# Setup of a two-layer convolution kernel: weights scaled in place and transposed, layer 1's selection placed between the weight groups, batch-norm factors for all channel tiles at once

### What does this kernel compute?

```python
def cbs(x, w, p, pad): return silu(bn_eval(conv2d(x, w, pad), p))
# layer 0, x is (8, 512, 32, 32)
x0 = gn(x)
t = cbs(x0, cv1_w, cv1_bn, 0)                    # 1x1, 512 -> 512
ys = [t[:, :256], t[:, 256:]]
for i in range(2):
    z = cbs(ys[-1], m_cv1_w[i], m_cv1_bn[i], 1)  # 3x3, 256 -> 256
    z = bot_attention(z, m_qkv_w[i], m_rw[i], m_rh[i])   # r = rw + rh is added to k
    z = silu(bn_eval(conv2d(z, m_cv2_w[i], 0), m_cv2_bn[i]))
    ys.append(ys[-1] + z)
x = x + cbs(concatenate(ys, axis=1), cv2_w, cv2_bn, 0)
# layer 1, on gn(x): a 1x1 convolution whose weights are selected by S and T
s, t = argmax(softmax(S, 1), 1), argmax(softmax(T, 1), 1)
s_gain, t_gain = softmax(S, 1)[arange, s], softmax(T, 1)[arange, t]
w_eff = conv * t_gain[:, None] * (t[:, None] == s[None, :])
p = argsort(t, stable=True)
x = x + conv2d(gn(x) * s_gain, w_eff)[:, p[p]]
```

### What does the change do?

GpSimd no longer fills a diagonal but multiplies the staged weights themselves by the row's factor; TensorE then transposes each block against the identity. For the two groups whose taps are summed, the scaled first taps are negated in place. The scaling of a group is planned two groups ahead of its banks. The first group's weights are the first load of the kernel. Layer 1's selection is cut into steps that stand between the groups, and one of its three mask products goes to GpSimd. Batch-norm tables are joined on GpSimd, and the factors of all 16 channel tiles are computed at once, as are the four position operands. The borders are cleared on GpSimd; the first 1x1 convolution waits on the last group's banks alone, and the 3x3 convolution on the borders.

```diff
         def setup_plan():
+            plan("w_load", 0)
+            plan("table_load")
+            plan("w_load", 1)
+            plan("w_load", 2)
+            plan("x_load", 0)
+            plan("other_load")
             plan("constants")
-            plan("x_load", 0)
-            for g in range(3):
-                plan("w_load", g)
             plan_group_scale(0)
-            plan("layer1_rows")
+            plan("l1_keys")
+            plan_group_scale(1)
+            plan("l1_row", 0)
             for g in range(len(GROUPS)):
-                if g + 1 < len(GROUPS):
-                    plan_group_scale(g + 1)
                 plan_group_banks(g)
+                if g + 2 < len(GROUPS):
+                    plan_group_scale(g + 2)
                 if g + 3 < len(GROUPS):
                     plan("w_load", g + 3)
+                if g < 2:
+                    plan("l1_row", g + 1)
                 if g == 1:
+                    plan("l1_ranks")
                     plan("gn_stats", 0, 0)
                     plan_gn(0, 0, "gn_mean")
                 if g == 2:
                     plan_gn(0, 0, "gn_var")
                     for t in range(CT):
                         plan("norm", 0, 0, t, wide_ring.take(("dve_lo", ("norm", 0, 0, t))))
-            plan("layer1_product")
+                    plan("l1_masks")
+                if 3 <= g < 3 + CT:
+                    plan("l1_rows", g - 3)
+                if g == 4:
+                    plan("bn_tables")
+                if g == 7:
+                    plan("l1_weights")
+                if g == 8:
+                    plan("r_operands")
             plan("bn_factors")
-            plan("r_operands")
             plan("setup_end")
 
...
@@ -801,9 +819,7 @@
                     name, at, rows, cols, taps = GROUPS[g]
                     src = stage[g % 3][:, 0:rows * cols * taps].rearrange("p (m c t) -> p m c t", m=rows, t=taps)
                     once(got_stage[g % 3], g)
-                    once(pool_small, "diag", g)
-                    if (name, at[0]) == ("c3", 0):
-                        once(pool_small, "tap_sums", g)
+                    once(pool_small, "scaled", g)
                     until_free(use)
                     n = 0
                     for m in range(m0, m0 + ms):
@@ -814,29 +830,31 @@
                                 w = src[:, m, cols, 3 * dy + 2 * unit_at] if unit_at < 2 else tap_sums[:, g % 2, unit_at - 2, cols, dy]
                             else:
                                 w = src[:, m, q // taps * P:(q // taps + 1) * P, q % taps]
-                            ins = e.matmul(setup_bank(use.slot)[:, n * P:(n + 1) * P], w,
-                                           diag[:, g % 3, m + (by_plane and unit_at == 0), :], start=True, stop=True)
+                            ins = e.transpose(setup_bank(use.slot)[:, n * P:(n + 1) * P], w, ident[:, :])
                             n += 1
                     ins.then_inc(*u_full.up("w", g, k))
...
+                elif kind == "l1_row":
+                    r, = a
+                    e.wait_ge(*dve_small.at("l1_diag", r))
+                    once(pool_small, "ones")
+                    for t in range(CT):
+                        ins = e.matmul(ps_o[:, 0, t * P:(t + 1) * P], ones, row_diag[:, t, :], start=True, stop=True)
+                    ins.then_inc(*o_full.up("l1_row", r))
+                elif kind == "l1_rows":
+                    m, = a
+                    once(pool_small, "l1_masked")
+                    once(dve_small, "gn_mean", 0, 0)
+                    if m:
+                        e.wait_ge(*dve_small.at("l1_wf", m - 1))
+                    for t in range(CT):
+                        ins = e.matmul(ps_o[:, 0, :], one_hot[:, t, m * P:(m + 1) * P], wl[:, t, :], start=t == 0, stop=t == CT - 1)
+                    ins.then_inc(*o_full.up("l1_rows", m))
+                elif kind == "l1_weights":
                     e.wait_ge(*act_cast.at("one_hot", CT - 1))
+                    e.wait_ge(*dve_small.at("l1_split", CT - 1))
+                    once(dve_small, "gn_var", 0, 0)
                     for c in range(CT):
                         for j in range(2):
-                            e.wait_ge(*dve_small.at("l1_split", CT - 1))
...
-                    for b in range(NB):
-                        for t in range(HT):
-                            e.wait_ge(*dve_small.at("r_parts", b, t))
-                            once(dve_small, "ident16")
-                            e.transpose(ps_o[:, 1, :].bitcast(F16)[:, 0:P], r_parts[:, :, :].rearrange("p a b -> p (a b)"),
-                                        ident16[:, :]).then_inc(*o_full.up("r", b, t))
+                    e.wait_ge(*dve_small.at("r_parts"))
+                    once(dve_small, "ident16")
+                    for t in range(NB * HT):
+                        ins = e.transpose(ps_o[:, 1, :].bitcast(F16)[:, t * P:(t + 1) * P], r_parts[:, t, :, :].rearrange("p a b -> p (a b)"), ident16[:, :])
+                    ins.then_inc(*o_full.up("r"))
                 elif kind == "setup_end":
-                    e.wait_ge(*dve_small.at("setup"))
-                    e.wait_ge(*pool_small.at("setup"))
+                    for k in range(len(banks_of(GROUPS[-1]))):
+                        once(act_cast, "w", len(GROUPS) - 1, k)
+                        once(dve_lo, "w", len(GROUPS) - 1, k)
...
+            def row_to_diag(r):
+                col = (sm[:, 5, 1, :], sm[:, 4, 0, :], sm[:, 3, 0, :])[r]
+                for t in range(CT):
+                    ins = e.tensor_scalar(row_diag[:, t, :], ident[:, :], col[:, t:t + 1], None, ALU.mult)
+                ins.then_inc(*dve_small.up("l1_diag", r))
...
-                    for r, (col, dst) in enumerate(((sm[:, 5, 1, :], k_row), (sm[:, 4, 0, :], s_row), (sm[:, 3, 0, :], g_row))):
-                        for t in range(CT):
-                            ins = e.tensor_scalar(row_diag[:, t, :], ident[:, :], col[:, t:t + 1], None, ALU.mult)
-                        ins.then_inc(*dve_small.up("l1_diag", r))
-                        e.wait_ge(*o_full.at("l1_row", r))
-                        small(e.tensor_copy(dst, ps_o[:, 0, :]))
+                    row_to_diag(0)
+                elif kind == "l1_row":
+                    r, = a
+                    e.wait_ge(*o_full.at("l1_row", r))
+                    small(e.tensor_copy((k_row, s_row, g_row)[r], ps_o[:, 0, :]))
+                    if r < 2:
+                        row_to_diag(r + 1)
...
                         small(e.tensor_scalar(cmp_, s_row, sm[:, 4, 1, t:t + 1], sm[:, 3, 1, t:t + 1], ALU.is_equal, ALU.mult))
-                        small(e.tensor_tensor(cmp_, cmp_, g_row, ALU.mult))
-                        e.tensor_tensor(wl[:, t, :], wl[:, t, :], cmp_, ALU.mult).then_inc(*dve_small.up("l1_masked", t))
+                        e.tensor_tensor(mask[:, t, :], cmp_, g_row, ALU.mult).then_inc(*dve_small.up("l1_mask", t))
...
+                elif kind == "bn_tables":
+                    t, raw = bn_tmp, bn_raw
+                    e.wait_ge(*pool_small.at("bn_raw"))
+                    e.tensor_scalar(t[:, 0, :], raw[:, 3, :], BN_EPS, None, ALU.add).then_inc(*dve_small.up("bn_var"))
+                    e.wait_ge(*pool_small.at("bn_rstd"))
+                    small(e.tensor_tensor(t[:, 2, :], t[:, 1, :], raw[:, 0, :], ALU.mult))
+                    small(e.tensor_tensor(t[:, 3, :], t[:, 2, :], raw[:, 2, :], ALU.mult))
+                    small(e.tensor_tensor(t[:, 0, :], raw[:, 1, :], t[:, 3, :], ALU.subtract))
+                elif kind == "bn_factors":
+                    t, end = bn_tmp, NORMS["cv2"][0]
+                    small(e.tensor_tensor(t[:, 1, :], t[:, 2, :], units, ALU.mult))
+                    e.tensor_scalar(par_t[:, :, 0], t[:, 1, :], 0.5 / WS, None, ALU.mult)
+                    e.tensor_scalar(par_t[:, :, 1], t[:, 0, :], 0.5, None, ALU.mult)
+                    for tiles, out_scale in ((slice(0, end), ACTIVATION_SCALE), (slice(end, NORM_TILES), 1.0)):
+                        e.tensor_scalar(par_y[:, tiles, 0], t[:, 1, tiles], 0.5 * out_scale / WS, None, ALU.mult)
+                        e.tensor_scalar(par_y[:, tiles, 1], t[:, 0, tiles], 0.5 * out_scale, None, ALU.mult)
...
-                    for b in range(NB):
-                        for t in range(HT):
-                            small(e.reciprocal(r_scale[:, b, t:t + 1], qkv_unit[:, b, 2 + t:3 + t]))
-                            small(e.tensor_scalar(rwh[:, b, t, :], rwh[:, b, t, :], r_scale[:, b, t:t + 1], WS / R_UNIT, ALU.mult, ALU.mult))
-                            small(e.tensor_copy(r_parts[:, 0, :], rwh[:, b, t, :]))
-                            e.tensor_tensor(r_parts[:, 1, :], rwh[:, b, t, :], r_parts[:, 0, :], ALU.subtract).then_inc(*dve_small.up("r_parts", b, t))
-                            e.wait_ge(*o_full.at("r", b, t))
```

(134 more changed lines are left out.)

81 lines of the change are left out of this document (25 added, 56 removed).

### Where does the old version spend its time?

The page is one execution under the profiler, slowest core; times in us unless marked ns, Lnnn a source line. Parts: engine busy times, 40 slices in busy tenths (PEclk is TensorE's granted clock), DMA queues, the critical chain, the costliest instruction groups (busy, mean ns, idle before and its releaser), DMA issues.

```text
span 3302.1 us, 62928 instructions
## 1 busy us (share of the span) xinstructions
PE 2951.3 (89%) x27780; PEld 1628.3 (49%) x27780; DVE 1950.7 (59%) x2679; ACT 1719.1 (52%) x2148; POOL 1126.3 (34%) x807
## 2 busy tenths in 40 slices
PE   3658999989998999989999899989999899999997
PEld 3525544544545545555445445455455454455453
DVE  5646565665657645665656656576565646566463
ACT  1224655374743737355553738337463656538372
POOL 1213541152511544135411525114431445015151
PEclk8879999999999999999999999999999999999998
DMA  4200010100002010100101000020001001010001
GB/s 140 90 26 30 2 39 27 52 30 25 16 26 80 2 39 11 67 30 2 39 27 52 30 39 2 26 80 2 39 14 64 30 1 40 27 55 2 1 8 45
DMA packets 35905, 112.01 MB, mean 34 GB/s; under 512 B 12976, under 2 KB 15024, under 8 KB 32944
## 3 DMA queue, kind: packets, MB, share of 16 engines
q1 hardware_dynamic: 35632, 107.98, 9.0%
HBM read 85.69 MB, written 22.28 MB: 33 GB/s over the span
## 4 chain that ended last, share of the span: by engine, by line
PE 67%; DVE 14%; ACT 10%; issue 4%; POOL 3%; DMA 1%; SPq 0%; POOLq 0%; DVEq 0%; ACTq 0%
PE ps_u L781 36%; PE ps_u L948 11%; PE ps_u L795 5%; DVE row_max L1375 4%; PE ps_o L969 4%; PE ps_u L922 3%; PE ps_o L970 3%; PE ps_o L971 3%; ACT ps_u L1131 2%; ACT wide L1131 2%; DVE wide L1152 1%; DVE probs L1385 1%; POOL y_rest L1495 1%; DVE o_nat L1395 1%; PE ps_u L817 1%
## 5 line engine op out<-in xcount | busy, mean ns | idle before, releaser
L1375 DVE TENSOR_REDUCE row_max<-ps_u 128x2 f32<-128x1024 f32 x512 | 616.6, 1221 | 228.6 <-PE ps_u L922 228.4
L1517 POOL TENSOR_TENSOR probs<-wide,probs 128x1024 f16<-128x1024 f32 x256 | 544.9, 2131 | 167.8 <-ACT probs L1135 157.2
L948 PE MATMUL ps_u<-qk 64*128 64x512 f16 x3072 | 422.5, 381 | 72.3 <-DVE probs L1385 35.2
L969 PEld LDWEIGHTS ps_o<-v_ext,probs 128*128 128x128 f16 x4096 | 374.9, 96 | 170.3 <-issue 139.3
L1152 DVE SCALAR_TENSOR_TENSOR wide<-wide 128x512 f32<-128x512 f32 x256 | 180.9, 709 | 433.7 <-ACT wide L1015 376.5
L969 PE MATMUL ps_o<-v_ext,probs 128*128 128x65 f16 x4096 | 431.7, 193 | 0.9
L970 PE MATMUL ps_o<-v_ext,probs 128*128 128x64 f16 x4096 | 429.1, 195 | 0.0
L971 PE MATMUL ps_o<-v_ext,probs 128*128 128x65 f16 x4096 | 426.4, 191 | 0.0
L781 PE MATMUL ps_u<-y_pad,w_c 128*128 128x512 f16 x1728 | 394.1, 383 | 0.0
L970 PEld LDWEIGHTS ps_o<-v_ext,probs 128*128 128x128 f16 x4096 | 380.5, 97 | 4.3
L971 PEld LDWEIGHTS ps_o<-v_ext,probs 128*128 128x128 f16 x4096 | 381.5, 99 | 0.0
(11 more groups left out here) (215 smaller groups left out, 4606.2 us busy)
## 6 DMA issues: line engine op xcount, KB each, us to landing
w_c<-w_c_dram SPq DMA_DIRECT2D x7, 3072.0 KB, 10.1
w_c<-w_c_dram SPq DMA_DIRECT2D x8, 2304.0 KB, 9.2
xn<-in_x_dram SPq DMA_DIRECT2D x32, 512.0 KB, 5.7
o_nat<-in_x_dram SPq DMA_DIRECT2D x64, 256.0 KB, 2.8
out_dram<-qk SPq DMA_DIRECT2D x32, 512.0 KB, 2.6
w_c_dram<-w_c SPq DMA_DIRECT2D x1, 3072.0 KB, 9.8
qk<-in_L_conv_m_cv_w_dram SPq DMA_DIRECT2D x2, 1152.0 KB, 7.1
probs<-in_L_conv_m_cv_w_dram SPq DMA_DIRECT2D x2, 1152.0 KB, 11.4
```

The costliest lines, as they stand in the source:

```text
L948: ins = e.matmul(ps_u[:, use.slot + q, :], lhsT, rhs, start=k == 0, stop=k == 3)
L969: e.matmul(o, p_part(s, 0)[:, cols], v_ext[:, jt, h, 0:HD + 1], start=first, stop=False)
L1375: e.reduce_max(row_max[:, g % 2, :, it, half], ps_u[:, use.slot:use.slot + 2, :], axis=AX.X).then_inc(*dve_max.up(i, b, g, half, it))
L1517: e.tensor_tensor(p_part(s, 1), wide[:, w.slot, :], p_part(s, 0), ALU.subtract).then_inc(*pool_lo.up("p", i, b, s))
```

### What were the times without the change?

| | before |
|---|---|
| median of three runs | 3306.73 us |
| the profiled execution's own time | 3303.84 us |
| its span | 3302.1 us |
| TensorE busy | 2951.3 us (89%) |
| VectorE busy | 1950.7 us (59%) |
| ScalarE busy | 1719.1 us (52%) |
| GpSimd busy | 1126.3 us (34%) |
| mean granted TensorE clock | 0.971 |

### What happened to the run time?

Run time went down by 1.3%.

The changed kernel takes 3260.43 us (median of four runs, 3256.70 to 3262.52) against 3304.36 us: a ratio of 0.9865, 95% interval 0.9847 to 0.9882. Run again beside a later kernel it took 3259.45 us. The profiled execution took 3261.79 us with a span of 3260.0 us, 42.1 us less than before.

What follows compares the result with a forecast made beforehand. The prediction took the setup before the first 1x1 product (204.38 us) to be bound by a chain, not one engine. Terms -9, -20, -8, -18 and +10 us make -45 us: 3262 us, range 3241 to 3281 us.

Steps and rivals of the forecast that it cites:

- The first weights ahead of all else: Start of the setup: the load's last 9.29 us are on the chain; loading the first weights first gives -9 us.
- Transposes for products with a diagonal: Weight groups in the setup: where the chain was TensorE's, transposes in place of diagonal products give an estimated -20 us.
- GpSimd's scaling: Weight groups: scaling 2,304 columns, about 3.8 us a group, mostly hides, but GroupNorm's factor and normalisation queue behind it: +10 us.
- A bank did become VectorE's to set: Weight groups: a bank of four blocks should be bound by VectorE's 684 ns and no longer by TensorE.
- Layer 1's products between the groups: Four row products and splits, 147.14 us to about 168 us, move between groups; TensorE's part hides, VectorE's stays: -8 us.
- The end: Last 23.2 us of setup, 181.14 us to 204.38 us, shrink to about 5 us: -18 us.
- The wait for GroupNorm's factor: Setup: GroupNorm's factor and its normalisation queue behind GpSimd's scaling, counted within that +10 us.
- The rival outcome: Setup: ten scalings, 3.4 us more each, and the GroupNorm wait cancel end and load; about 3315 us, no own chance.

### Why was the prediction right, and where its terms were not?

The prediction was 3262 us and the kernel takes 3260.43 us; the forecast sum was -45 us and the start of the first 1x1 product moved by -43.91 us. The main cause is that the first weights arrive earlier and that the serial work behind the last weight group is gone. With the diagonals and the two pieces of layer 1's selection both put back, so that of the large parts only the new order of loads and the new end are left, the first product starts at 170.66 us and the kernel takes 3270.43 us: loads and end, with the small parts that stay beside them, give 33.72 us of the 43.91 us. The transposes, GpSimd's scaling and the interleaved selection together give the other 10.19 us. The sum came out right with terms of other sizes. That their errors cancel, a load term of about half of what it measured against a transpose term half as large again as its own, is luck.

- **The first weights ahead of all else, forecast -9 us: about half of what it gave.** VectorE's first maximum over weights starts at 6.35 us instead of 23.19 us. With the old order of loads put back alone it starts 17.6 us later, the first product 19.94 us later, and the kernel takes 3276.70 us. Of the 19.94 us, 3.40 us go to a lower granted clock of TensorE at the end of the setup in that profile (0.63 instead of 0.85, 26.59 us instead of 23.19 us for the same work); about 16.5 us are the load's. The forecast took the load's own 9.29 us from the chain. In the profile before, that load starts at 13.80 us, behind the issues of the small tables, layer 1's weights and the image in the same queue. This time goes too: the load's piece of the chain now begins at 0.79 us and lasts 5.46 us.
- **Transposes for products with a diagonal, forecast -20 us, and GpSimd's scaling, forecast +10 us: both mis-sized by a third to a half, their sum nearly right.** With diagonals and unscaled weights put back alone the first product starts 7.24 us later, which answers to the -10 us of both terms; 4.74 us of it arise behind layer 1's weight products, where the last two groups stand. With the scaling left out the start comes 5.75 us earlier, so the scaling costs 5.75 us and the transposes by themselves give about 13 us (7.24 + 5.75, an estimate that leaves the filling of diagonals out). A bank did become VectorE's to set, as forecast: VectorE's idle time ahead of the 3x3 weights' subtractions fell from 8.5 us to 0.1 us, and it is 8.1 us with the diagonals back alone. But this did not follow from the numbers that the forecast gave for it: four transposes of 273 ns are 1.09 us, more than the 684 ns of a subtraction. They overlap, which the forecast did not say: four banks (sixteen transposes) took 1.95 us at a granted clock of 1.00 and 3.65 us at 0.50, and at 0.50 TensorE still set a bank. As to the scaling, what was too dear was the price of a scaling. From 1704 ns for 1024 columns in the normalisation, the forecast made 3.8 us for 2,304 columns; the measured means are 2.19 us and 2.24 us. The normalisation multiplies and adds by two factors per row, the scaling multiplies by one and adds a constant zero; no run separates the two forms.
- **Layer 1's products between the groups, forecast -8 us: right in size.** With the selection in two pieces again the first product starts 6.63 us later and the kernel takes 3268.98 us. With the diagonals back as well the interleaving is worth only 2.95 us (170.66 us against 167.71 us).
- **The end, forecast -18 us: right.** With the old end put back alone the start is 16.62 us later and the time 3275.42 us. The end did not shrink to about 5 us as forecast but to 0.57 us between the last subtraction and the first product (22.98 us with the old end); 5.79 us came back as work and waits between the groups.
- **What no term held: VectorE held up by GpSimd.** In the changed kernel the 128x128 products with the identity take 642 ns on average where they took 282 ns, and the 128x512 comparisons 1543 ns where they took 482 ns. That is 8.6 us over these 16 instructions, all in VectorE's serial work; how much of it reached the first product no run measures as a whole. Moving only the position pattern to GpSimd's idle start brought four of these products from 2.90 us down to 0.87 us and the first product 2.81 us forward. So a GpSimd instruction beside them was the cause in that place. The Trainium skill (SBUF — State Buffer, "Who interferes with whom") says that VectorE and GpSimd share a port pair under an exclusive lock, that a VectorE instruction in a two-port mode, or with two SBUF inputs beside a GpSimd instruction that reads SBUF, contends for it, and that the second to issue fully blocks. The traces agree, down to instructions of 2 columns, 1.98 us beside a tap sum and 0.16 us otherwise; in which mode a VectorE instruction ran, no trace here shows.
- **The wait for GroupNorm's factor** grew as the forecast feared, from 4.03 us to 10.27 us. But with GroupNorm planned ahead of the fifth group's scaling, layer 1's first row product starts 13.13 us earlier, its weight products 6.34 us and the first 1x1 product only 2.95 us. TensorE then idles for 7.45 us ahead of the fifth group's transposes, whose scaling now comes later, and the last 3.39 us go to a lower granted clock in that profile (0.63 instead of 0.85).

The four parts undone one at a time cost 19.94 + 7.24 + 6.63 + 16.62 = 50.43 us, more than the 43.91 us that they gave together. The surplus is not overlap, for then the single costs would add up to less. It shows that parts help each other: added to loads and end alone, the transposes with their scaling bring 3.56 us (170.66 us to 167.10 us) and the interleaving 2.95 us, but both together 10.19 us. That is 3.68 us of the surplus. The 3.40 us of lower clock in the run with the old order of loads are about the rest.

The rival outcome, ten scalings one after another on the chain, did not come about: of ten scalings of 1.9 us to 2.8 us, 23.5 us in all, 5.75 us reached the first product. That the scaling is planned two groups ahead is the likely reason; no run plans it nearer to its group.

One difference stays open. With the diagonals back the first product starts 7.24 us later, the first 3x3 product 5.6 us later (338.7 us against 333.1 us), and the span is only 2.1 us longer. Part of it is TensorE's clock: the first sixty pieces of the 1x1 products take 13.12 us at a granted clock of 1.00 there and 14.81 us at 0.88 in the changed kernel, whose first ones run at 634 ns instead of 379 ns. The remaining 3.5 us are within what the runs of one kernel differ by (spans of 3254.9 us to 3260.7 us).

### What carries over to other kernels?

In a setup that is one chain over five engines, read when a load starts as well as how long it lasts: the issues queued ahead of it are part of its price. Price a GpSimd operation with its effect on VectorE's instructions beside it, and put GpSimd's independent work where VectorE idles. Moving a step earlier in a common list delays every engine that has to wait at it: the position operands planned ahead of layer 1's weight products cost 7.33 us of the start (155.37 us against 148.04 us), while GroupNorm, the position pattern, the weight products and the second half of the batch-norm tables, reordered together, brought the kernel from 3259.45 us to 3248.22 us on one chip. And look at the granted clock before a difference of a few microseconds is put down to an edit: here 3.4 us of two of the starts was the clock of the profiled execution.

### What did the runs show of the hardware?

In several places VectorE instructions with two inputs in SBUF, and tensor-scalar ones on several columns, were held until the GpSimd instruction beside them ended, even when they work on 2 to 6 columns (1.98 us and 1.88 us instead of 0.16 us and 0.17 us). Others kept their time beside GpSimd in the same trace: a reduction over 1,536 columns (1.75 us beside tap sums, 1.75 us with GpSimd idle), six subtractions with one input in PSUM (3.67 us beside a scaling, 3.68 us with GpSimd idle) and tensor-scalar instructions on one column (0.15 us beside a scaling).

TensorE's granted clock was lower in the windows in which the change leaves it less to do. Windows of 20 us (length, then busy us of PE, PEld, VectorE, ScalarE and GpSimd, granted clock, DMA share, GB/s), the changed kernel:

```profile
20.00:40.00 20.00, 7.77 (x50) 7.09 (x48) 19.51 (x36) 4.80 (x10) 7.17 (x6) 0.79 0.67 165
40.00:60.00 20.00, 4.26 (x21) 4.26 (x22) 17.75 (x31) 4.43 (x8) 7.09 (x4) 0.50 0.21 74
```

And with the diagonals back:

```profile
20.00:40.00 20.00, 18.28 (x86) 18.09 (x85) 14.41 (x29) 5.54 (x10) 1.78 (x5) 1.00 0.50 89
```

At 0.50 the clock is at 1.2 GHz, at 1.00 at 2.4 GHz; 0.79 is a mean of both. How full a window is does not settle its clock: before the change TensorE was busy for 5.91 us between 20 us and 40 us, and the granted clock was 1.00. The lighter work that the change leaves to TensorE runs partly at the lower level: the first row product, behind 30.70 us of idling, takes 6.25 us at a granted clock of 0.59, and the second 3.60 us at 1.00. A part that TensorE is spared may therefore be worth less than its time at the full clock, where the engine stays on the chain afterwards; this is argued from these rows, and no run isolates it.
